# A two-layer decoder on one core: the order of work in the attention stage is changed at both ends of a group

**Trace summary.** The page is one execution under the profiler, slowest core; times in us unless marked ns, Lnnn a source line. Parts: engine busy times, 40 slices in busy tenths (PEclk is TensorE's granted clock), DMA queues, the critical chain, the costliest instruction groups (busy, mean ns, idle before and its releaser), DMA issues. The chain is left out here.

```text
span 3044.8 us, 48894 instructions
## 1 busy us (share of the span) xinstructions
PE 2579.8 (85%) x14958; PEld 2093.9 (69%) x14958; DVE 1750.5 (57%) x3790; ACT 1257.2 (41%) x2905; POOL 390.3 (13%) x278
## 2 busy tenths in 40 slices
PE   6888898859999999999999997347878778787786
PEld 4566666558888888888888885235656556565565
DVE  1222223245666666666666664547686776867765
ACT  2332332234444444444444441426455464554543
POOL 0000000121111111111111110021211212212120
PEclk9999999879999999999999998577989889898797
DMA  5222222002222222222222223300000000000000
GB/s 147 66 65 65 65 65 59 29 25 79 78 78 78 78 78 78 78 78 78 78 78 78 78 76 83 92 0 14 20 2 18 4 15 19 2 18 6 14 10 8
DMA packets 170892, 157.98 MB, mean 52 GB/s; under 512 B 32899, under 2 KB 164493, under 8 KB 170797
## 3 DMA queue, kind: packets, MB, share of 16 engines
q1 hardware_dynamic: 166700, 153.29, 19.2%
q10 hardware_dynamic: 4096, 3.67, 0.4%
HBM read 82.44 MB, written 7.34 MB: 29 GB/s over the span
## 5 line engine op out<-in xcount | busy, mean ns | idle before, releaser
L903 PE MATMUL experts_bank<-experts_w,experts_slotsT 128*128 128x256 f32 x2048 | 479.3, 379 | 0.9 <-DMA experts_bias<-in_L_ffn_b 0.8
L903 PEld LDWEIGHTS experts_bank<-experts_w,experts_slotsT 128*128 128x128 f32 x2048 | 382.4, 190 | 52.7 <-DMA experts_bias<-in_L_ffn_b 1.2
L1049 DVE SCALAR_TENSOR_TENSOR mixed<-mixed,experts_rescale,experts_bank 112x257 f32<-112x257 f32 x512 | 234.4, 475 | 233.5 <-PE experts_bank L913 233.2
L913 PE MATMUL experts_bank<-experts_y,experts_combineT 128*112 128x257 f32 x1024 | 286.7, 386 | 4.2 <-DMA experts_y<-experts_y_mixed 3.4
L872 PE MATMUL experts_bank<-experts_phi,x2T 128*112 128x128 f32 x2048 | 252.9, 279 | 37.1 <-DMA experts_phi<-in_L_ffn_phi 36.4
L872 PEld LDWEIGHTS experts_bank<-experts_phi,x2T 128*112 128x112 f32 x2048 | 243.3, 182 | 45.6 <-issue 39.5
L883 PE MATMUL experts_bank<-experts_dispatch,X 112*128 112x128 f32 x2048 | 259.9, 278 | 3.9 <-POOL experts_dispatch L1064 3.9
L883 PEld LDWEIGHTS experts_bank<-experts_dispatch,X 112*128 112x128 f32 x2048 | 254.8, 194 | 11.5 <-POOL experts_dispatch L1064 4.2
L1064 POOL TENSOR_TENSOR experts_dispatch<-experts_dispatch,experts_factors 112x1024 f32<-112x1024 f32 x48 | 112.1, 2364 | 1028.1 <-DVE experts_factors L1021 1028.1
L1038 DVE TENSOR_TENSOR experts_y_mixed<-experts_bank,experts_bias 128x512 f32<-128x512 f32 x256 | 176.2, 688 | 112.9 <-PE experts_bank L903 99.8
L927 ACT ACTIVATE experts_slotsT<-experts_bank 128x512 f32<-128x512 f32 x256 | 152.9, 597 | 172.4 <-PE experts_bank L883 172.4
(11 more groups left out here) (312 smaller groups left out, 4433.5 us busy)
## 6 DMA issues: line engine op xcount, KB each, us to landing
experts_y<-experts_y_mixed SPq DMA_DIRECT2D x1024, 64.0 KB, 2.0
experts_w<-in_L_ffn_W SPq DMA_DIRECT2D x16, 1024.0 KB, 5.6
attn_key_scale<-in_x SPq DMA_DIRECT2D x32, 448.0 KB, 9.2
attn_ctx_rows<-in_ctx SPq DMA_DIRECT2D x8, 1500.0 KB
experts_bias<-in_L_ffn_b SPq DMA_DIRECT2D x16, 512.0 KB, 6.4
attn_bias<-in_fside_BxSxS SPq DMA_DIRECT2D x8, 656.2 KB, 19.5
short_ctx_rows<-in_ctx SPq DMA_DIRECT2D x32, 128.0 KB, 2.4
attn_x_in<-in_x SPq DMA_DIRECT2D x8, 448.0 KB, 11.0
```

The lines of the kernel that those rows point to most:

```text
L903: last = nc.tensor.matmul(bank[:, i * D:(i + 1) * D], slotsT[:, k, (2 * pair + i) % HELD, n, :], w[:, n, k, :], start=(k == 0), stop=(k == ...
L913: nc.tensor.matmul(outs.banks[j % 2][0:S, 0:D + 1], combineT[:, j, :], y[:, Y_HOME[j // 8], j % 8, :], start=True, stop=True).then_inc(out ...
L1049: nc.vector.scalar_tensor_tensor(sums, sums, rescale[:, j:j + 1], outs.banks[j % 2][0:S, 0:D + 1], ALU.mult, ALU.add).then_inc(outs.moved, 1)
```

**Starting point.**

- time, median of 3 runs: 3029.09 us (3029.01 to 3034.24)
- profiled execution: its own time, and its span: 3046.51 us, 3044.8 us
- TensorE matmul busy over the span: 2579.8 us (85%)
- VectorE, ScalarE, GpSimd busy: 57%, 41%, 13%
- attention stage, start to the last transposes of x2: 0 to about 632 us
- from one group's query products to the next (302.83 to 376.92 us): 74.1 us
- TensorE, eight score products of one batch at granted clock 1.00: 3.60 us
- last turn: wait for the context ahead of its transposes: 6.86 us

**Computes.**

```python
def _L0_attn_ref(q, k, v, ...):
    scale = q[:, ::s // 4].reshape(b, -1)
    qk = jnp.einsum('bsd,btd->bst', q, k)
    softmax_qk = jax.nn.softmax(qk * scale[:, None, :], axis=-1)
    return jnp.einsum('bst,btv->bsv', softmax_qk, v)
def _L0_xattn_ref(q_in, k_in, v_in, phi..., ...):
    Q = q_in @ Wq.T + bq
    K = k_in @ Wk.T + bk
    V = v_in @ Wv.T + bv
    att = jnp.einsum('bsd,btd->bst', Q, K) * scale
    att = att + beta_risk * phi_risk + beta_prio * phi_prio - beta_impl * phi_impl
    w = jax.nn.softmax(att, axis=-1)
    return jnp.einsum('bst,btd->bsd', w, V)
...
x = _layernorm(x + _L0_attn_ref(x, L0_attn_k, L0_attn_v, ...))
x = _layernorm(x + _L0_xattn_ref(x, ctx_1024, ctx_1024, fside_BxSxS2_0, ...))
...
```

**Modification.** Only the list of names is changed. At the start of a group the transposes of x1 and the query products (`x1T`, `qT`) come before the context's transposes; the third and fourth of these now stand between the second scores and the bias products. The third product with V (`A.av2`) moves from in front of `X.wexp2` to behind `X.logits3`, and `A.pT3` goes behind `X.out1`. At the end `X.x2_norm` comes before `A.av3`, and `X.x2T` behind `A.x1_norm`. The steps themselves are as they were.

```diff
-    order = Order(["A.xT", "A.qk0", "X.ctxT0", "X.ctxT1", "A.exp0", "X.x1T", "X.ctxT2", "X.qT", "A.pT0", "A.qk1", "X.bias",
-                   "X.ctxT3", "A.exp1", "A.av0", "X.qkT", "A.pT1", "A.qk2", "X.logits0", "A.av1", "A.exp2", "X.wexp0", "X.logits1",
-                   "X.wT0", "A.pT2", "A.qk3", "X.wexp1", "X.mean0", "X.wT1", "X.logits2", "A.exp3", "A.av2", "X.wexp2", "X.out0",
-                   "X.mean1", "X.wT2", "X.logits3", "A.pT3", "X.out1", "X.wexp3", "X.mean2", "X.wT3", "X.out2", "X.mean3",
-                   "X.out3", "A.av3", "X.x2_norm", "X.x2T", "A.x1_norm"], "A",
+    order = Order(["A.xT", "A.qk0", "X.x1T", "A.exp0", "X.qT", "X.ctxT0", "A.pT0", "X.ctxT1", "A.qk1", "X.ctxT2", "X.ctxT3",
+                   "X.bias", "A.exp1", "A.av0", "X.qkT", "A.pT1", "A.qk2", "X.logits0", "A.av1", "A.exp2", "X.wexp0", "X.logits1",
+                   "X.wT0", "A.pT2", "A.qk3", "X.wexp1", "X.mean0", "X.wT1", "X.logits2", "A.exp3", "X.wexp2", "X.out0",
+                   "X.mean1", "X.wT2", "X.logits3", "A.av2", "X.out1", "X.wexp3", "A.pT3", "X.mean2", "X.wT3", "X.out2", "X.mean3",
+                   "X.out3", "X.x2_norm", "A.av3", "A.x1_norm", "X.x2T"], "A",
```

**After the run.** The kernel now needs 1.7% less time.

| | before | after |
|---|---|---|
| time, median | 3029.88 us (3029.01 to 3034.24) | 2979.91 us (2974.11 to 2982.15) |
| ratio | | 0.9826 (0.9809 to 0.9843) |
| profiled execution, its span | 3044.8 us | 2977.6 us |
| last transposes of x2 (end of the attention stage) | 630.64 us | 576.87 us |
| a turn, mean of five, from query products to query products | 74.2 us | 66.1 us |

The kernel is 50 us faster, 1.74%. The profiled execution of before was itself some 17 us above its median, so the 67 us between the two spans are not all the change's. Most of the excess lies behind the attention stage: from its end to the end of the span it took 2414.2 us, after the change 2400.7 us, and 2399.6 to 2406.6 us in the eight kernels of the experiments, though nothing is changed there. The stage itself ends 53.8 us earlier.

A forecast was written before the change was run, and what follows sets the result against it. TensorE was taken to bound the attention stage: 4.4 us a turn of idle time plus 2 of clock, 6.4 us times 7 turns, is 45 us; 2 more for the last group, less 4, gives 43: 2986 us, range 2966 to 3008.

The forecast's parts named there:

- The idle time to be removed in a turn: TensorE's three largest waits in the attention stage, 5.8 us a turn, less what stays: 4.4 us a turn won.
- the end as a separate term: End of a group: normalising x2 earlier nearly removes TensorE's 2.75 us wait and brings back most of the clock behind it.
- the context's wait: Start of a group: context asked for about 7 us later in TensorE's order, TensorE earlier too; 0.7 of 1.4 us left.
- the clock: First score products behind the 2.75 us wait, 5.25 us against 3.60: about 3 us a turn with transposes, 2 counted.
- The wait ahead of x2's transposes: End of a group: x2 ready at about 358.7 us, TensorE busy until 358.92 us, so the 2.75 us wait nearly goes.
- The wait ahead of the bias: Start of a group: two context transposes, about 1.6 us of work, take nearly all of a 1.6 us wait.
- The 0.4 us for bunched context evictions: Start of a group: context evictions bunched on ScalarE may cost 0.4 us a turn.
- The last turn: Last group, which waited 6.9 us for its context, does x1's transposes and queries meanwhile: 2 us more won.
- The 4 us that I took off for what I overlooked: Whole kernel: a deduction of 4 us from the summed gain, leaving 43 us.
- The way to slower: Third product with V moved: TensorE waits, clock halves, ScalarE evictions bunch; 8 us a turn lost against 6, 3043 us; slower 0.05.

**Why the prediction was right, and where its steps missed.**

**The outcome.** Forecast was a gain of 43 us, measured 50 (3029.88 to 2979.91 us, ratio 0.9826, interval 0.9809 to 0.9843). The direction and both mechanisms, removed idle time and a higher clock, are there. The idle time to be removed in a turn was forecast at 4.4 us and was 4.35 (42.6 to 20.9 us in five turns). That these agree so closely is luck: terms that I had too high and terms that I had left out cancelled, as told below.

**The main cause.** The reorder of the start of a group gives most of it: with that part alone the kernel went from 3038.93 to 2996.78 us, 42 us. It has two halves. With only x1's transposes and the query products moved ahead of the context's transposes, the kernel went from 3037.74 to 3017.45 us, 20 us. Two context transposes in the wait ahead of the bias products give the other 21 us: TensorE's wait there falls from 1.56 to 0.29 us, and the work behind it runs at a higher clock, together 4.1 us a turn.

**Why the start and not the end.** The context load set the length of a turn before the change. It is asked for behind the fourth mean, and TensorE could go on with it 17.7 us later before, 18.0 us with the end alone changed and 17.9 us after the change. So a turn was these 18 us plus all that TensorE does from the first context transposes to the next fourth mean. The change takes x1's transposes and the query products (0.93 and 3.27 us of work) out of that second part and lets them run while the load is under way, and it fills the wait of the bias products in it. With the end alone changed, which lies in the first part, the kernel stayed at 3041.42 us. With the context asked for batch by batch, and so earlier, the same change of the end was worth 24 us (3020.77 to 2996.59 us). That shows that it was the load in which the end's gain was lost. The load was the limit by a small margin only: asking for it earlier, with nothing else changed, made a turn 1.2 us shorter and won 17 us in all (3037.74 to 3020.77 us). With the start alone changed TensorE no longer waited for the context at all.

**Step that failed: the end as a separate term.** I counted the wait of 2.75 us ahead of x2's transposes and the half clock behind it as won by the end's reorder. The wait did go, in every kernel with that end. But alone it was worth nothing: it came back as a wait for the context of 6.6 us a turn in place of about 1.5. Only with the start changed too, which moves the point where the context is needed, is it worth something: 2.1 us a turn, from 68.2 to 66.1 us, and that includes the moved third product with V, which was not tried apart from it. I had the row that would have told me: a wait for a load whose request hangs on an earlier step of the same loop means that work saved between the two only makes that wait longer.

**Term mis-sized: the context's wait.** I left 0.7 us of 1.4 a turn; 1.3 us stayed (6.4 us in five turns). I had put TensorE's arrival about 7 us later by the new order. The transposes of x1 and the queries put 4.8 us between the first scores and the context's transposes, and the end's reorder takes about 5 us away, so TensorE arrives 16.1 us behind the request where it was 16.4, and the load's 17.9 us still end last.

**Term mis-sized: the clock.** Forecast 2 us a turn, measured 3.8: the same matmuls take 61.9 us a turn in place of 65.7, at a granted clock of 0.99 against 0.93. I priced one stretch at half clock, the one behind the idle 2.75 us. There was a second, behind the wait of 1.56 us and the small bias products, here before the change:

```profile
311.87 1.73 PE L520 MATMUL attn_scores<-attn_columns,attn_qT 128*112 128x1 f32 x16 [1.56 <-DVE attn_top L655]
314.19 5.24 PE L493 MATMUL attn_bank<-attn_v_rows,attn_probsT 128*112 128x256 f32 x16
```

The granted clock was 0.51 and the first product with V took 5.24 us, not 3.62. That was so in four of seven turns (5.10 to 5.30 us). With two context transposes put ahead of the bias it is so in two of seven (5.37 us). That the stretch ahead of x2's transposes is worth clock by itself was shown by filling that wait with 20 useless transposes, with the context loaded early: 18.6 us, 2.7 us a turn. With the context loaded late the same filler gave nothing (3043.52 against 3038.93 us), as the clock then fell in the longer wait for the context.

The Trainium skill, "TensorE: Matmul & The Clock Gate", section "What's actually happening", says that a gate sets TensorE's clock by how busy it has been, and shows two states, 1.2 and 2.4 GHz. The trace agrees: with the useless transposes and the late load, the granted clock was 0.50 behind the wait of 4.21 us for the context, and 1.00 before it.

**Terms that held or cancelled.** The wait ahead of x2's transposes went wholly, 2.76 us a turn where I had counted 2.55. The wait ahead of the bias fell by 1.3 us a turn (7.8 to 1.4 us in five), a little less than I said. The 0.4 us for bunched context evictions did not show as a wait. The wait for the queries fell by 0.6 us a turn, which I had left out; the wait ahead of the first scores rose by 0.2 us, left out as well. That is why the sum came right with the context's term wrong. The last turn won 4.9 us against my 2: it had waited 6.86 us for its context. The 4 us that I took off for what I overlooked were a guess, and no run shows them. The profiled stages differ by 53.8 us and the medians by 50.0; what makes up that difference stays open.

**The way to slower.** I feared that without the third product with V behind the third logits TensorE would wait for the exponentials and the mean. It waits 0.2 us a turn, and not for these but for VectorE to read the third logits out of their bank. With this middle part of the order alone changed the kernel took 3047.9 against 3038.93 us, ratio 1.0024 (1.001 to 1.0038). The new wait is 1.4 us of that; most of the rest is the same matmuls at a lower clock, 4.2 us more in five turns. What brings the clock down there stays open, as does what the middle costs or gives within the whole change.

**What to carry to other kernels.**

Where an engine waits even a little for a load at the same place in each turn, find the step that the request hangs on. If that step is in the same loop, the turn is the load's time plus the work from its landing to that step: move work out of that part, or ask earlier and in pieces. As long as the load is the limit, work saved elsewhere only lengthens the wait. Price TensorE's short waits with what stands behind them: with waits of 1.6 and 2.8 us filled, the matmuls themselves took 2.8 and 3.0 us a turn less.

**What the runs showed of the hardware that I had not expected.**

The granted clock (the column behind POOL) fell to half not only behind an idle stretch of 2.75 us. Before the change it also fell behind one of 1.56 us followed by 16 products of a single column (1.73 us):

```profile
314.00:317.00 3.00, 3.00 (x10) 2.31 (x9) 0.00 (x1) 2.24 (x4) 2.64 (x4) 0.51 0.00 0
```

After the change it still falls at that place in some turns, though the wait there is only 0.29 us; in this one TensorE had waited 1.83 us for the context 9 us before:

```profile
356.00:359.00 3.00, 3.00 (x10) 2.23 (x11) 0.33 (x2) 0.51 (x2) 2.40 (x4) 0.55 0.00 0
```

With the start alone changed, where TensorE has the same 0.29 us there but never waits for the context, the product behind it was at full clock in all seven turns. What exactly brings the clock down in one turn and not in the next was not settled. Behind the wait of 0.95 us ahead of the first scores the scores took 3.68 us, full clock, in all six turns after the change that follow such an end.

A load of 1500 KB, with loads of 656, 448 and 448 KB asked for behind it, let TensorE go on 17.7, 18.0 and 17.9 us after its request in three orders of work, and 17.4 to 18.3 us in the first five turns of all three. TensorE's order hardly touched it. In the sixth turn, with 656 and 448 KB behind it, it was 16.6 to 17.3 us, and in the seventh, with 656 KB alone, 16.0 to 16.2 us; whether the other loads make the difference was not tried.
